# Ten moves of each pair on SyncE and six on GpSimd, with new orders on all engines

## The edit

SyncE issues the first ten of each pair's sixteen moves instead of eleven, GpSimd the last six instead of five, with a semaphore more for each parity. The order of every engine's calls is another; SyncE's order of pairs is as it was. TensorE and ScalarE make the same calls as before. Three steps of the feed-forward quantisation, `xq_set(0)`, `xq_unit(1)` and `xq_sign(3)`, go from GpSimd to VectorE, and `xq_sign(0)` and `hq_sign(2)` from VectorE to GpSimd. GpSimd's list is shown whole, of the others the beginning and the end.

```diff
@@ -34,7 +34,7 @@
     GROWN = 1 + 2.0 ** -22
     LARGE, MAGIC = 0x40800000, 0x0B400000
 
-    SYNC_MOVES, ACT_MOVES = 11, 0
+    SYNC_MOVES, ACT_MOVES = 10, 0
     POOL_MOVES = 16 - SYNC_MOVES - ACT_MOVES
 
     PE_TURNED = (15,)
@@ -450,28 +450,28 @@
-            warm(20); x_turn(0); warm(7); biases(); project(0, 1); project(0, 0); project(1, 1); project(1, 0)
-            scores(0, 1); vproj(0); scores(0, 0); scores(0, 2); vproj(1); project(2, 0); scores(1, 0); x_turn(1)
-            scores(1, 1); project(2, 1); vproj(2); vproj(3); scores(1, 2); vproj(4); vproj(5); scores(2, 1)
...
-            project(15, 1); oproj(9); oproj(10); values(11); scores(14, 2); scores(15, 2); scores(15, 1); oproj(11)
-            values(12); xq_turn(0); ffn_weights(); oproj(12); scores(15, 0); gate_up(0, 0); gate_up(0, 1); values(13)
-            turn_on_pe(15, 1, 0); turn_on_pe(15, 2, 0); turn_on_pe(15, 1, 1); turn_on_pe(15, 2, 1); oproj(13)
-            turn_on_pe(15, 0, 0); turn_on_pe(15, 0, 1); values(14); values(15); oproj(14); oproj(15); xq_turn(1)
-            gate_up(2, 1); xq_turn(3); gate_up(3, 0); down(0); gate_up(3, 1); warm_end(7); warm_end(5); warm_end(26)
-            warm_end(5); hq_turn(1); warm_end(5); down(1); hq_turn(2); down(2); hq_turn(3); down(3)
+            warm(20); x_turn(0); warm(7); biases(); project(0, 0); project(1, 0); project(0, 1); project(1, 1)
+            vproj(0); scores(0, 0); scores(0, 1); scores(0, 2); scores(1, 0); vproj(1); x_turn(1); project(2, 0)
+            scores(1, 1); project(2, 1); scores(1, 2); vproj(2); vproj(3); vproj(4); vproj(5); scores(2, 0)
...
+            project(15, 0); oproj(9); oproj(10); values(11); scores(14, 2); scores(15, 2); scores(15, 1); oproj(11)
+            ffn_weights(); xq_turn(0); values(12); scores(15, 0); gate_up(0, 0); gate_up(0, 1); values(13); oproj(12)
+            oproj(13); turn_on_pe(15, 2, 0); turn_on_pe(15, 1, 0); turn_on_pe(15, 0, 0); turn_on_pe(15, 2, 1)
+            turn_on_pe(15, 1, 1); turn_on_pe(15, 0, 1); values(14); values(15); oproj(14); oproj(15); xq_turn(1)
+            gate_up(2, 1); xq_turn(3); gate_up(3, 0); gate_up(3, 1); down(0); warm_end(7); warm_end(5); warm_end(26)
+            hq_turn(1); warm_end(5); warm_end(5); down(1); hq_turn(2); down(2); hq_turn(3); down(3)
@@ -591,24 +591,25 @@
-            x_root(0); x_root(1); normalise(0, 1); res_bias(0); normalise(0, 0); normalise(1, 0); move(0, 2)
-            move(0, 0); normalise(1, 1); move(0, 4); move(0, 1); move(0, 3); move(1, 4); move(1, 3); move(1, 2)
-            move(1, 0); normalise(2, 1); normalise(2, 0); move(1, 1); move(2, 4); normalise(3, 0); normalise(3, 1)
-            move(2, 2); move(2, 1); move(2, 3); move(2, 0); wf4(); normalise(4, 1); normalise(4, 0); move(3, 2)
-            move(3, 0); move(3, 4); move(4, 2); move(3, 1); move(3, 3); move(4, 4); normalise(5, 1); normalise(5, 0)
-            res_bias(1); move(4, 3); move(4, 1); move(4, 0); normalise(6, 0); move(5, 3); move(5, 2); normalise(6, 1)
-            move(5, 0); move(6, 1); move(5, 1); move(5, 4); move(6, 3); normalise(7, 1); move(6, 4); normalise(7, 0)
-            move(6, 2); move(6, 0); move(7, 1); move(7, 3); normalise(8, 1); move(7, 2); normalise(8, 0); move(7, 4)
-            move(7, 0); normalise(9, 1); move(8, 0); move(8, 2); move(8, 3); move(8, 1); normalise(9, 0); move(9, 0)
-            move(8, 4); move(9, 3); move(9, 4); normalise(10, 1); move(9, 2); normalise(10, 0); move(9, 1); wf9()
-            move(10, 0); move(10, 4); normalise(11, 1); move(10, 1); normalise(11, 0); move(10, 2); move(10, 3)
-            move(11, 0); normalise(12, 1); move(11, 3); normalise(12, 0); move(11, 1); f_root(0); move(11, 2)
-            move(12, 1); move(12, 3); move(12, 0); move(11, 4); move(12, 2); normalise(13, 1); normalise(13, 0)
-            xq_unit(0); move(12, 4); move(13, 2); normalise(14, 0); move(13, 0); xq_set(0); move(13, 3)
-            normalise(14, 1); f_root(1); move(13, 4); move(14, 4); move(13, 1); move(14, 1); move(14, 3); move(14, 2)
-            move(14, 0); normalise(15, 1); normalise(15, 0); xq_unit(1); hq_unit(0); hq_sign(0); hq_set(0); xq_set(1)
-            f_root(2); f_root(3); xq_sign(2); xq_unit(2); xq_set(2); xq_sign(3); xq_unit(3); xq_set(3); hq_unit(1)
-            hq_set(1); hq_unit(2)
+            x_root(0); x_root(1); normalise(0, 0); normalise(0, 1); move(0, 5); move(0, 0); normalise(1, 0)
+            move(0, 1); normalise(1, 1); move(0, 2); move(0, 3); normalise(2, 0); move(0, 4); wf4(); normalise(2, 1)
+            move(1, 3); move(1, 2); move(1, 1); move(1, 0); move(1, 4); move(1, 5); move(2, 1); move(2, 3); move(2, 4)
+            normalise(3, 1); move(2, 2); move(2, 0); move(2, 5); normalise(3, 0); normalise(4, 1); move(3, 1)
+            normalise(4, 0); move(3, 2); move(3, 3); move(3, 5); move(3, 4); move(3, 0); normalise(5, 0)
+            normalise(5, 1); move(4, 5); move(4, 0); move(4, 3); move(4, 1); move(4, 4); move(4, 2); wf9(); move(5, 3)
+            normalise(6, 1); normalise(6, 0); move(5, 2); move(5, 0); move(5, 5); move(5, 4); move(5, 1)
+            normalise(7, 0); normalise(7, 1); move(6, 1); move(6, 4); move(6, 0); move(6, 3); move(6, 2); move(7, 0)
+            move(7, 1); move(6, 5); move(7, 5); normalise(8, 1); move(7, 4); normalise(8, 0); move(7, 2); move(7, 3)
+            normalise(9, 0); move(8, 5); move(8, 2); move(8, 1); normalise(9, 1); move(8, 0); res_bias(0); move(8, 3)
+            move(8, 4); move(9, 4); move(9, 0); normalise(10, 1); move(9, 3); move(9, 5); move(9, 1); move(9, 2)
+            normalise(10, 0); normalise(11, 0); res_bias(1); move(10, 0); move(10, 3); move(10, 2); move(10, 1)
+            f_root(0); normalise(11, 1); move(10, 5); f_root(1); move(10, 4); normalise(12, 0); normalise(13, 0)
+            move(11, 0); normalise(12, 1); move(11, 2); xq_unit(0); move(11, 5); move(11, 3); move(11, 1); move(11, 4)
+            move(12, 4); move(12, 3); normalise(13, 1); xq_sign(0); move(12, 5); move(12, 2); move(12, 0); move(12, 1)
+            move(13, 2); normalise(14, 0); move(13, 3); move(13, 1); normalise(14, 1); move(13, 0); move(13, 5)
+            move(13, 4); move(14, 1); move(14, 0); move(14, 2); move(14, 3); move(14, 4); move(14, 5)
+            normalise(15, 1); normalise(15, 0); hq_sign(0); hq_unit(0); hq_set(0); xq_set(1); f_root(2); f_root(3)
+            xq_sign(2); xq_unit(2); xq_set(2); xq_unit(3); xq_set(3); hq_unit(1); hq_set(1); hq_sign(2); hq_unit(2)
@@ -752,34 +753,34 @@
-            load_first(); keep_high(1, 0); take_x(0); keep_high(0, 0); keep_high(2, 0); take_biases(); keep_high(2, 1)
-            keys(0); queries(0); keep_high(0, 1); keep_high(1, 1); queries(1); keys(1); take_v(0); exp(0, 1, 0)
...
-            exp(14, 2, 1); exp(15, 2, 0); exp(15, 2, 1); normalise(14, 2); take_z(12); take_xq(0); take_weights()
-            exp(15, 1, 0); exp(15, 1, 1); tanh(0, 0); tanh(0, 1); exp(15, 0, 0); exp(15, 0, 1); normalise(15, 2)
-            take_z(13); take_turned(15, 1, 1); take_turned(15, 1, 0); take_turned(15, 2, 0); take_turned(15, 0, 1)
-            take_turned(15, 2, 1); take_turned(15, 0, 0); take_z(14); take_z(15); take_xq(1); take_hq(0); tanh(1, 0)
-            tanh(1, 1); take_xq(2); tanh(2, 0); tanh(2, 1); take_xq(3); tanh(3, 0); tanh(3, 1); take_hq(1); take_hq(2)
+            load_first(); keep_high(0, 0); take_x(0); keep_high(1, 0); keep_high(2, 0); keep_high(2, 1); take_biases()
+            queries(0); queries(1); keys(0); keep_high(1, 1); keys(1); take_v(0); keep_high(0, 1); exp(0, 0, 0)
...
+            take_weights(); normalise(14, 2); exp(15, 1, 0); take_xq(0); take_z(12); exp(15, 2, 0); exp(15, 2, 1)
+            exp(15, 1, 1); tanh(0, 0); tanh(0, 1); exp(15, 0, 0); exp(15, 0, 1); normalise(15, 2); take_z(13)
+            take_turned(15, 2, 1); take_turned(15, 1, 0); take_turned(15, 1, 1); take_turned(15, 2, 0)
+            take_turned(15, 0, 1); take_turned(15, 0, 0); take_z(14); take_z(15); take_xq(1); tanh(1, 0); tanh(1, 1)
+            take_hq(0); take_xq(2); tanh(2, 0); tanh(2, 1); take_xq(3); tanh(3, 0); tanh(3, 1); take_hq(1); take_hq(2)
@@ -1055,49 +1056,50 @@
-            x_stat(0); x_var(0); x_norm(0); keep_low(1, 0); x_low(0); keep_low(0, 0); keep_low(2, 0); x_stat(1)
-            keep_low(2, 1); keep_low(1, 1); x_var(1); row_max(0, 1, 0); row_max(0, 1, 1); row_max(0, 0, 0)
...
-            turn(13, 1); turn(13, 2); turn(13, 0); xq_sign(0); xq_grid(0); row_max(14, 2, 0); xq_up(0); invert(14, 0)
-            row_max(15, 2, 0); row_max(14, 2, 1); row_max(15, 2, 1); xq_down(0); invert(14, 1); row_max(15, 1, 0)
-            invert(14, 2); row_max(15, 1, 1); turn(14, 0); turn(14, 2); turn(14, 1); row_max(15, 0, 0); f_norm(1)
-            invert(15, 1); row_max(15, 0, 1); invert(15, 2); xq_max(1); swiglu1(0, 0); swiglu1(0, 1); swiglu2(0, 0)
-            invert(15, 0); swiglu2(0, 1); xq_scale(1); xq_inv(1); hq_max(0); hq_scale(0); hq_inv(0); hq_grid(0)
```

(102 more changed lines are left out.)

28 lines of the change are left out of this document (5 added, 23 removed).

## What the kernel has to compute

```python
x = L0_attn_normalized_resid_pre                    # (16, 512, 128)
def attn(x):                                        # x is layernorm(x)
    q = einsum('bpd,hdk->bphk', x, Qs) + Qbs        # k and v likewise
    scores = einsum('bqhk,bKhk->bhqK', q, k) / sqrt(64)
    attn = softmax(where(causal, -100000.0, scores), axis=-1)
    z = einsum('bKhk,bhqK->bqhk', v, attn)
    return einsum('bqhk,hkd->bqd', z, O) + Ob
def ffn(x):                                         # x is layernorm(x)
    gate, y = fp4_linear(x, w_gate), fp4_linear(x, w_up)
    return fp4_linear(silu(gate) * y, w_down)
def fp4_linear(x, w):
    return einsum('bsk,nk->bsn', fp4_quant_dequant(x), fp4_quant_dequant(w))
x = x + attn(layernorm(x))
x = x + ffn(layernorm(x))
```

## Baseline

| what | us |
|---|---|
| median of 3 runs (lowest to highest) | 186.56 (185.56 to 187.4) |
| profiled execution, its own time | 185.09 |
| its span on the slowest core | 183.4 |
| spans of all eight cores | 180.7 to 183.4 |
| busy TensorE / VectorE / ScalarE / GpSimd | 170.7 / 157.4 / 137.9 / 114.6 |
| SyncE's moves in the chain that ended last | 41% of the span |

### Profiler output for the unedited kernel

One profiled execution on the slowest core, in us unless ns is written; L12 is line 12 of the kernel. 1 busy time (PEld: TensorE's weight loads), 2 busy tenths in 40 slices (PEclk: granted clock), 3 DMA queues, 4 the chain that ended last, 5 costly groups with the idle time before them and its releaser, 6 DMA issues.

```text
span 183.4 us, 4226 instructions; the slowest of 8 cores (180.7 to 183.4 us)
## 1 busy us (share of the span) xinstructions
PE 170.7 (93%) x1108; PEld 117.0 (64%) x1108; DVE 157.4 (86%) x498; ACT 137.9 (75%) x394; POOL 114.6 (62%) x206
## 2 busy tenths in 40 slices
...
GB/s 125 202 145 203 34 5 76 183 211 141 144 163 164 200 163 179 198 163 179 165 199 172 169 181 180 184 209 162 135 206 157 57 0 0 0 2 4 29 11 75
DMA packets 20920, 23.71 MB, mean 129 GB/s; under 512 B 10360, under 2 KB 14416, under 8 KB 20896
## 3 DMA queue, kind: packets, MB, share of 16 engines
...
## 4 chain that ended last, share of the span: by engine, by line
SPq 42%; PE 29%; ACT 10%; issue 7%; DMA 5%; DVE 3%; POOL 1%; ACTq 0%; POOLq 0%; DVEq 0%
SPq L214 41%; ACT sc L627 5%; PE bank L320 4%; DMA w_in<-in_L_attn_Ks 4%; PE bank L350 3%; PE bank L433 3%; PE bank L275 3%; PE bank L296 3%; PE bank L276 2%; PE bank L277 2%; DMA pT<-w_in 2%; PE bank L405 2%; PE bank L447 2%; PE bank L407 1%; PE bank L330 1%
## 5 line engine op out<-in xcount | busy, mean ns | idle before, releaser
L627 ACT ACTIVATE sc<-sc,negmax 128x384 f32<-128x384 f32 (+3 forms) x128 | 70.5, 562 | 0.0
L819 DVE CUSTOM_DVE_ANT_0 sc<-bank,mask 128x512 f32<-128x512 f32 (+3 forms) x128 | 56.3, 479 | 3.2 <-PE bank L320 2.7
L548 POOL TENSOR_SCALAR sc<-sc,rinv 128x384 f32<-128x384 f32 (+1 forms) x96 | 51.0, 544 | 12.4 <-DVE rinv L829 11.7
L320 PE MATMUL bank<-k_sb,q_sb 64*128 64x384 f32 (+3 forms) x256 | 41.6, 451 | 0.1
L350 PE MATMUL bank<-pT,v 128*64 128x384 f32 (+2 forms) x256 | 37.2, 412 | 2.6 <-issue 1.4
L320 PEld LDWEIGHTS bank<-k_sb,q_sb 64*128 64x128 f32 x256 | 21.3, 186 | 14.5 <-issue 9.8
L350 PEld LDWEIGHTS bank<-pT,v 128*64 128x64 f32 x256 | 17.1, 136 | 14.8 <-issue 10.8
L627 ACT ACTIVATION_READ_ACCUMULATOR sc<-sc,negmax 128x1 f32 x128 | 25.8, 201 | 0.0
L842 DVE STREAM_TRANSPOSE squares<-sc 128x1024 f32<-128x1024 f32 (+1 forms) x24 | 24.1, 1042 | 0.9 <-DMA pT<-squares 0.5
L214 POOL DMA_DIRECT2D pT<-squares x40 | 20.6, 515 | 5.8 <-DVE squares L842 4.0
L842 DVE STREAM_TRANSPOSE w_in<-sc 128x1024 f32<-128x1024 f32 (+1 forms) x21 | 21.6, 1052 | 1.9 <-POOL sc L548 1.7
...
## 6 DMA issues: line engine op xcount, KB each, us to landing
...
```

Source lines behind the costliest of these rows:

```text
L320: last = nc.tensor.matmul(to[a][:, at:at + m], q_sb[rows, hs % 2, P * i:P * i + P], k_sb[rows, hs % 2, 0:m], start=True, stop=True)
L548: last = nc.gpsimd.tensor_scalar(p, p, rinv[:, h % 2, a, i:i + 1], 1.0, ALU.mult, ALU.mult)
L627: last = nc.scalar.activation(p, p, ACT.Exp, scale=-1.0, bias=negmax[:, he % 2, a, i:i + 1], accum_out=rsum[:, he % 2, a, i:i + 1])
L819: last = nc.vector.tensor_tensor_reduce(out=sc[:, h % 2, a, AT[i]:AT[i] + m], in0=bank_at[f"S{c}{a}", h][:, at:at + m], in1=mask[:, SEQ - ...
```

## Forecast, written ahead of the run

The prediction took SyncE's issue queue, with ScalarE and TensorE also full, to bound attention, leaving only the end lag to gain. 186.6 less 3 gave 183.5 us, 8 times in 10 between 180.8 and 187.8.

## Measured

Slower: a run takes 9.5% more time than it did.

| kernel | us, median | ratio to before [95%] |
|---|---|---|
| before | 186.98 (4 runs) | 1 |
| after | 204.5 (4 runs, 203.93 to 204.78) | 1.0954 [1.0824, 1.1084] |
| after, measured again (11 runs, before beside it 13) | 188.32 (before 187.12) | 1.0039 [1.0002, 1.0077] |

The first ratio can't be read as the new orders' work alone: in every one of those executions of the kernel after, TensorE ran on at least six of the eight cores at a lower granted clock, and the comparison sets them beside runs of before of 185.56 to 187.4 us, without before's fourth run, which took 204.99 us as well.

The account below looks back on a forecast made before the run.

Parts of the forecast that it names:

- The step on SyncE: In attention, 15 of 165 issues fewer, 9.5 us of queue; at most the 5.7 us end lag can be had, likeliest 3 us.
- The step on GpSimd: In attention, 15 added moves of 0.50 us, 7.5 us more; at 17.80 of 20 us busy it just holds them.
- the prediction's rival: GpSimd, over 19 of 20 us busy, delays normalisations, turns and values: about 190 us; slower by over 1% had chance 0.16.
- The steps on ScalarE and TensorE, and on the feed-forward part: ScalarE's and TensorE's unchanged work limits the attention body's speed; feed-forward stays about as long, counted as nothing.

## Review

### Why the prediction was wrong

Forecast was 183.5 us, 3 us gained, from a SyncE queue that was thought to hold up the end. Measured was 204.5 us. In a second measurement, at full clock, the new kernel took 186.6 to 188.5 us and the old one beside it 185.9 to 187.7, a ratio of 1.0039 [1.0002, 1.0077]: no gain there either.

**The main cause of the 204.5 us is TensorE's granted clock.** It fell to 0.81 about 15 to 17 us after the start and stayed there for nearly the whole span, on six of eight cores of the profiled execution (201.3 to 202.2 us); the two cores that kept the full clock took 183.4 and 186.4. At that clock TensorE is busy 191.8 us, where it was 170.7, and makes up 90% of the chain that ended last. It is not the change's own work: the same kernel at full clock took 1.0039 of before. Why the clock fell in every execution of the first measurement stays open, and so does whether the new orders fall into the lower clock more readily than the old: in the second measurement it fell in 3 of 11 executions of the new kernel and in 1 of 13 of the old, and on a third occasion in 5 of 13 of the old. The old start in the new kernel, the new start in the old kernel and the new split alone kept the full clock, in four executions each.

**The step on SyncE failed by its price.** It said: SyncE issues back to back, is 5.7 us behind GpSimd at the end, the values of the last pairs wait for it, and about 3 us of that can be had. Its queue time was sized rightly: a pair's burst of moves fell from 7.1 us to 6.3 (medians). But with ten moves on SyncE, GpSimd's five and one of the sixteen left out, in the old orders, the kernel took 0.995 [0.991, 0.999] of before: 0.9 us, not 3. Half of the 5.7 us was no lag: on the slowest core pair 14's turns were done at 132.9 us and SyncE began its moves at 135.67, 2.8 us later, and the rest is that SyncE issues eleven moves in a row where GpSimd issues five. And little waited for that lag: TensorE stood idle 2.6 us ahead of its value matmuls in the whole kernel, and 0.8 us with the ten moves and the five. The lag itself went as forecast: SyncE began pair 14 only 0.2 us behind its turns, and 104.1 us behind pair 0's start instead of 106.7. But the turns came no earlier, 103.9 us behind pair 0's start in both, and part of the gain was lost between pair 14's moves and the end (48.7 us instead of 47.7). SyncE's share of the chain went from 41% to nothing for those 0.5%. The Trainium skill, "Perfetto Trace Analysis", DMA Optimizations, says that spreading DMAs over the engines that can issue them may help if the bottleneck is descriptor generation, seen as an issuing engine that looks busy with it. SyncE looked so, and the 0.995 shows that it hardly was one here.

TensorE's wait ahead of its value matmuls, read in one profiled execution each, goes along with the measured times where only the moves differ. In the old orders it is 0.8 us with ten and five moves on SyncE and GpSimd (0.995), 2.6 with eleven and five (1), 4.1 with ten and six (1.0143); in the new orders 2.9 with ten and five (about 1.003), 3.6 with ten and six (1.0039), 7.2 with eleven and five (1.047). By this row the gain would have been put at no more than 2.6 us, less what stays.

**The step on GpSimd was half right.** It said that 7.5 us more would just fit. GpSimd's busy time, in which its moves are counted, rose by 8.1 us (114.6 to 122.7). In the old orders it did not fit: ten and six took 1.0143 [1.0089, 1.0197], 1.9% above the kernel without the sixth move, and TensorE waited for GpSimd's last moves. That is the way by which the prediction's rival came to about 190 us, and this kernel took 189.4. In the new orders it did fit: 1.0039 with the move, about 1.003 without.

**The steps on ScalarE and TensorE, and on the feed-forward part, held at full clock.** From 20 to 140 us ScalarE was busy 115.0 us before and 115.2 after, VectorE 114.0 and 113.6, TensorE 118.1 and 115.9. With all three that full, relief of a fourth queue has little room: with it alone, in the old orders, ScalarE came to 116.8 and TensorE to 119.1 of 120 us. That this is the reason is read from the trace, and no run isolated one of the three. From the last residual sum to the end it was 32.5 us before (150.94 to 183.4) and 32.5 after (154.24 to 186.7).

**The new orders make up for most of the split, and no more.** The prediction gave them no price. The split alone costs 1.4%; the new orders bring it back to 0.4%. With eleven and five moves the new orders took 1.047 [1.0404, 1.0535]. In the middle they run ahead (pairs 3 to 9 start within 42.9 us instead of 45.9), but pair 1 comes 9.7 us behind pair 0 instead of 7.1, and pairs 9 to 11 take 18.5 us instead of 14.2. The new orders' first 30 us alone, put into the old kernel, brought the same late pair 1 (9.6 us) and cost 1.27% [0.63%, 1.91%]; how much of that the seam between the two sets of orders added was not separated. Moving six calls out of the later gap closed it to 16.4 us and opened one of 12.4 us before the next pair, for 1.0192 [1.0119, 1.0264] in all. So why the gaps lie where they lie is still open.
